# Third search aimed ahead of a norm, select in two parts, second tile's low values rounded earlier

## The edit

GpSimd aims the third search (tile 2) ahead of the norm of (3, 0) instead of behind it, and does the norm of (1, 6) behind the fourth round instead of the third. On VectorE, `select` is split behind its first, full-width operation; both norms are applied ahead of it, (2, 3) first, and the low rounding of (3, 0) stands between its two parts. `v_to_lo(1)` moves from behind the route of (3, 0), where it followed a wait for the sixth threshold, to directly behind the gate's product for tile 2; `apply_route` then stands ahead of that wait.

```diff
 # GpSimd
             rstd(2, 3)
+            aim(2)
             rstd(3, 0)
-            aim(2)
-            searches(2, 0, 1, 2)
+            searches(2, 0, 1, 2, 3)
             rstd(1, LEAD + 1)
-            searches(2, 3, 4, 5)
+            searches(2, 4, 5)
...
 # VectorE
             def select(t):
+                select_begun(t)
+                select_ended(t)
+
+            def select_begun(t):
                 h = t % 2
                 mag = mags[h]
                 ...
                 link(dve.scalar_tensor_tensor(out=masked[:, 0:I], in0=mag, scalar=thr[h], in1=mag,
                                               op0=ALU.is_le, op1=ALU.mult))
+
+            def select_ended(t):
+                h = t % 2
                 link(dve.max(cand8, masked[:, 0:I]))
                 ...
@@
             norm_stats(3, 0)
-            select(1)
+            norm_apply(2, 3)
             norm_apply(3, 0)
-            norm_apply(2, 3)
+            select_begun(1)
             x_to_lo(3, 0)
+            select_ended(1)
             mask(1)
             check(1)
             gated(2)
+            v_to_lo(1)
             add_ffn(1, LEAD)
             norm_stats(1, LEAD + 1)
             choose(number[3, 0])
             route(number[3, 0])
+            apply_route(number[3, 0])
             dve.wait_ge(thr_ready[0], rounds_before(2) + 5)
-            v_to_lo(1)
-            apply_route(number[3, 0])
-            dve.wait_ge(thr_ready[0], rounds_before(2) + 6)
             p_to_lo(number[3, 0])
```

## What the kernel has to compute

```python
x = x + 0.5 * ffn(layernorm(x))      # call 1
x = x + attn(layernorm(x))           # call 2
x = x + 0.5 * ffn(layernorm(x))      # call 3

def ffn(x):                          # 2048 rows of 512; 64 experts of rank 16
    scores = x @ Wr.T
    top_vals, top_idx = top_k(scores, 16)
    G = scatter(softmax(top_vals))
    h = einsum('nd,krd->nkr', x, A)
    return einsum('nkr,kdr->nd', h * G[:, :, None], B) * 2.0

def attn(x):
    s = silu(x @ w_gate.T)           # rows of 1376
    s = where(|s| among the 688 smallest of its row, 0, s)
    return (s * (x @ w_up.T)) @ w_down.T
```

## The kernel as it stood

| | |
|---|---|
| time, median of 3 | 705.01 us (704.41 to 706.15) |
| the profiled execution | 707.09 us, span 705.3 us |
| TensorE busy | 694.2 us (98%) |
| VectorE busy | 466.0 us (66%) |
| ScalarE busy | 359.0 us (51%) |
| GpSimd busy | 215.7 us (31%) |
| granted TensorE clock, mean | 1.0 |

### One profiled run, no edit

The page is one execution under the profiler, slowest core; times in us unless marked ns, Lnnn a source line. Parts: engine busy times, 40 slices in busy tenths (PEclk is TensorE's granted clock), DMA queues, the critical chain, the costliest instruction groups (busy, mean ns, idle before and its releaser), DMA issues.

```text
span 705.3 us, 10453 instructions
## 1 busy us (share of the span) xinstructions
PE 694.2 (98%) x3736; PEld 337.7 (48%) x3737; DVE 466.0 (66%) x952; ACT 359.0 (51%) x467; POOL 215.7 (31%) x545
## 2 busy tenths in 40 slices
PE   6999999999999999999999999999999999999998
PEld 4444444445444444544445444444444444444445
DVE  5989777776675566647666576566746665638853
ACT  5778887535445253463535535254453545676210
POOL 3122433513315142340523315142240424344000
DMA  8797404245334152541514324252341414223542
GB/s 324 204 277 193 73 15 77 46 96 105 72 72 90 45 87 60 87 90 43 105 30 102 75 60 90 42 102 46 84 78 31 86 30 102 31 57 71 87 90 76
DMA packets 171484, 62.30 MB, mean 88 GB/s; under 512 B 163136, under 2 KB 163520, under 8 KB 171424
## 3 DMA queue, kind: packets, MB, share of 16 engines
q1 hardware_dynamic: 171424, 61.56, 40.7%
HBM read 16.97 MB, written 4.19 MB: 30 GB/s over the span
## 4 chain that ended last, share of the span: by engine, by line
PE 81%; POOL 5%; issue 4%; ACT 4%; DVE 3%; DMA 2%; SPq 0%; DVEq 0%; POOLq 0%; ACTq 0%
PE ps L624 15%; PE ps L625 15%; PE ps L626 15%; PE ps L734 11%; PE ps L738 11%; PE ps L735 11%; ACT signs L978 3%; POOL small L543 2%; DMA mem<-w_a 1%; POOL small L540 1%; POOL small L539 1%; POOL small L541 1%; DMA mem<-mem 0%; DVE mem L1371 0%; DVE tops L1373 0%
## 5 line engine op out<-in xcount | busy, mean ns | idle before, releaser
L978 ACT ACTIVATE signs<-mem,small 128x1376 bf16<-128x1376 f32 x112 | 161.4, 1441 | 147.7 <-POOL small L543 128.8
L624 PE MATMUL ps<-w_a_hi,xt_f 128*128 128x512 f16 x248 | 94.0, 379 | 0.0
L626 PE MATMUL ps<-w_a_lo,xt_f 128*128 128x512 f16 x248 | 94.0, 379 | 0.0
L735 PE MATMUL ps<-w_b_lo,pt_hi 128*128 128x512 f16 x248 | 94.0, 379 | 0.0
L625 PE MATMUL ps<-w_a_hi,xt_f 128*128 128x512 f16 x248 | 94.0, 379 | 0.0
L734 PE MATMUL ps<-w_b_hi,pt_hi 128*128 128x512 f16 x248 | 94.0, 379 | 0.0
L624 PE MATMUL ps<-w_g_hi,xt 128*128 128x512 f16 (+1 forms) x192 | 68.5, 357 | 0.1
L626 PE MATMUL ps<-w_g_lo,xt 128*128 128x512 f16 (+1 forms) x192 | 68.5, 357 | 0.0
L625 PE MATMUL ps<-w_g_hi,xt 128*128 128x512 f16 (+1 forms) x192 | 68.5, 357 | 0.0
L626 PE MATMUL ps<-w_u_lo,xt 128*128 128x512 f16 (+1 forms) x192 | 68.5, 357 | 0.0
L625 PE MATMUL ps<-w_u_hi,xt 128*128 128x512 f16 (+1 forms) x192 | 68.5, 357 | 0.0
(11 more groups left out here) (151 smaller groups left out, 1225.2 us busy)
## 6 DMA issues: line engine op xcount, KB each, us to landing
x<-x SPq DMA_DIRECT2D x14, 256.0 KB, 2.9
out<-x SPq DMA_DIRECT2D x13, 256.0 KB, 2.3
mem<-w_g SPq DMA_DIRECT2D x4, 688.0 KB, 8.2
mem<-w_u SPq DMA_DIRECT2D x4, 688.0 KB, 6.5
mem<-w_d SPq DMA_DIRECT2D x5, 512.0 KB, 7.7
mem<-w_a SPq DMA_DIRECT2D x4, 512.0 KB, 6.8
mem<-w_b SPq DMA_DIRECT2D x4, 512.0 KB, 9.1
pt_hi<-p_hi SPq DMA_TRANSPOSE x32, 3.2
```

The source lines that it names most:

```text
L624: pe.matmul(dst, x_hi, w_hi, start=start, stop=False)
L626: return pe.matmul(dst, x_hi, w_lo, start=False, stop=stop)
L735: pe.matmul(dst, x_hi[:, c, :], lo[m.name][:, c, :], start=False, stop=False)
L978: act.activation(signs[:, :], mags[h], ACT.Sign, bias=thr[h], scale=-1.0, accum_out=bal[h]).then_inc(counted[h], 1)
```

## Measured

About level: a run takes 0.32% less time than it did.

| | before | after |
|---|---|---|
| median, first comparison, 8 runs each | 705.92 us | 703.62 us |
| ratio and its 95% interval | | 0.9968 (0.9958 to 0.9979) |
| profiled execution: its time, span | 707.09, 705.3 us | 702.41, 700.6 us |
| TensorE: first product of (1, 5) | 121.06 us | 118.27 us |
| from there to the first product of (3, 0) | 26.62 us | 24.83 us |

What follows compares the result with a forecast made beforehand. The prediction took TensorE to bound the kernel. 705.0 us less 1.6 for the one wait, plus 0.1 for a remainder, gave 703.5 us, range 702.5 to 705.1.

Steps and rivals of the forecast that it cites:

- One wait is the most there is to get, 1.6 us: TensorE's only wait after the start-up, for the transposed high half of the second tile's values; about 1.6 us at most returns.
- The 0.1 us that I had added for a remainder: Addition to the forecast time, 0.1 us, on top of 705.0 less 1.6.
- The wait hangs on the high rounding's place behind the third count: ScalarE rounds the second tile's values only behind the third count, at 135.56, though its check released them at 132.76 plus 0.06.
- The aim comes about 3 us earlier and the third count ends near 133: Third search: aim about 3 us earlier, third count ending near 133, rounding near 134.4, transfer near 138, ahead of TensorE at 138.9.
- GpSimd's stalls may come back in the search: A stall of up to 1.6 us may return in a search round under the first part of select or the mask.
- The low half is ready in time: Low half, rounded straight behind the gate's product, lands near 140; needed only about 4.8 us into the down product.
- The next product's transfer is issued near 142.7 with little slack: Product after the down product, reached at 146.1 instead of 147.68: transfer issued near 142.7 instead of 144.11, landing near 145.9.
- The time on the other side, 706.5 us through a late flag: Flag or routing slips further under GpSimd stalls; TensorE waits twice for about 1.5 us each, giving 706.5 us.

## Review

### Why the prediction was right, and where it was off

The main cause of the measured outcome is the one wait of TensorE between the start-up and the repeating part. Before, the high half of the second tile's masked values was rounded behind the third search's third count; its transposed copy landed late, and TensorE's first down product for that tile started 1.77 us behind its own pace. With GpSimd's earlier aim that count ends 2.3 us earlier, the copy lands 0.7 us ahead of TensorE and the wait is gone. The stretch from TensorE's first product of (1, 5) to its first of (3, 0) takes 24.83 us instead of 26.62, in both traces taken of the kernel after, and the 553.0 us behind it are unchanged to 0.11 us. The kernel took 703.62 us against 705.92 (0.9968, 0.9958 to 0.9979), and when it was timed again 703.64 against 705.46 (0.9972, 0.9962 to 0.9982), where 1.79 us is 0.9975. The wait, from the timelines of TensorE, kernel before:

```profile
121.06 0.38 PE L734 MATMUL ps<-w_b_hi,pt_hi 128*128 128x512 f16 x1
...
138.55 0.38 PE L626 MATMUL ps<-w_a_lo,xt_f 128*128 128x512 f16 x1
140.54 0.38 PE L734 MATMUL ps<-w_d_hi,mem 128*128 128x512 f16 x1 [1.61 <-DMA mem<-mem]
```

In the kernel after, the same two products start 0.22 us apart, at 135.76 and 135.98 us.

The forecast time, 703.5 us, lies 0.1 us from the measured 703.62, and that is in part luck. The forecast took 1.5 us off the 705.0 us of three runs. In the first comparison the kernel before took 0.9 us more than that and the gain came out 0.8 us larger, and the two nearly cancel; timed again, the gain was 1.8 us. I had given 14 in 100 to a gain of over 0.3% and 81 in 100 to a change within 0.3%. The first comparison lies just beyond that line (0.9968), the second just inside it (0.9972), and both intervals hold the line, so the runs don't decide between the two.

- **One wait is the most there is to get, 1.6 us.** The mechanism held; the term was mis-sized. I had taken the wait as the profile prints it. These 1.6 us count from the modelled end of the product before, 0.38 us behind its start, while back-to-back products start every 0.22 us. By starts, 138.55 plus 0.22 against 140.54, the wait was 1.77 us, and the stretch gave back 1.79. The Trainium skill, Perfetto Trace Analysis, section Tensor Engine Instruction, says that the end shown for a matmul is computed from its size and not observed; this trace agrees, since each product "ends" 0.16 us after the next has started. The 0.1 us that I had added for a remainder did not come.
- **The wait hangs on the high rounding's place behind the third count.** Right. With only that rounding put ahead of the count and the low rounding moved too, aim and norms as before, the down product waited for nothing and the kernel took 703.6 us (0.9978).
- **The aim comes about 3 us earlier and the third count ends near 133.** Right: from the start of (1, 5) the aim begins at 1.0 us instead of 4.3, and the count ends at 12.2 us instead of 14.5. In the clock of the trace before, that end is 133.3.
- **GpSimd's stalls may come back in the search.** Right: the first operation of the norm for (3, 0) fell from 1.54 to 0.32 us, and 1.60 us under the selection and 1.43 us under the mask took its place. The gain comes from where the aim stands more than from fewer stalls: with GpSimd's order changed alone, the norm still stalled for 1.48 us and the kernel took 703.65 us against 705.13 (0.9979), 1.63 us of the stretch; the missing 0.15 us was a wait for the low half. With VectorE's norms and the split select alone it was 704.22 us (0.9989) and 1.09 us.
- **What stalls GpSimd.** The selection and the mask each read two operands from SBUF. GpSimd's small operations, 0.19 to 0.34 us when free, took 1.42 to 1.62 us when they fell under one of these two, in one case 1.97 us. Under the maximum of the selection, with one such operand, they took 0.19 and 0.31 us. The Trainium skill, SBUF — State Buffer, section SBUF: two separate sides, says that of a VectorE operation with two SBUF inputs and a GpSimd operation that reads SBUF, the one that starts first holds the port they share for its whole length and blocks the other. The traces agree where the VectorE operation came first: in the kernel before, the selection ran from 122.90 to 124.55 us and the norm's operation from 123.06 to 124.60. The one of 1.97 us, in the kernel with the norms and the split `select` alone, is printed as starting 0.2 us ahead of the selection and still ended with it; that one does not fit by the printed starts.
- **The low half is ready in time.** Right for the change: it landed 3.4 us before it was wanted. But my prediction told it as an aside, and it is the next limit. With the high rounding ahead of the count and the low one left behind the fifth threshold (the account of the change calls it the sixth; counted with the aim as the first, the wait is for the fifth), the kernel took 704.95 us (1.0, 0.9989 to 1.0012): TensorE waited 1.9 us for the low half instead of 1.6 us for the high one. With the low rounding moved alone nothing came either (705.43 us, 1.0001), and VectorE stood 1.8 us waiting for the high half. Neither half is worth anything without the other. GpSimd's earlier aim brings both nearly in time, because the fifth threshold comes earlier with it; the low half was still 0.15 us late with that alone.
- **The next product's transfer is issued near 142.7 with little slack.** Right: 142.5 in the clock of the trace before. The transfer took 3.0 us and not the 3.2 I had taken, and landed 0.4 us before TensorE came to it; the low part landed 0.4 us ahead too, and TensorE did not wait for either. In the kernel without the earlier aim, with high and low rounding moved, the transfer was issued 1.0 us later, and TensorE waited 0.6 us there (0.48 us printed).
- **The time on the other side, 706.5 us through a late flag.** It did not come; the flag was written 2.3 us later against TensorE and still about 1.8 us before TensorE took it.

What the medians of the first comparison show beyond 1.79 us, another 0.5 us, lies inside its interval, and the second comparison showed 1.8 us. That the profiled spans differed by 4.7 us is mostly start-up: TensorE reached (1, 5) at 118.27 us in one trace of the kernel after and at 119.05 in the other.

### What to carry to other kernels

When one engine is busy 98% of the span, list its waits: their sum is the ceiling of a change in the order of the others' work, and starts compared with starts size a wait better than the idle time printed. Behind a wait for one half of an operand the other half stands in line, so look up when each lands before moving one; the cheapest move here was to let the long chain of small steps (aim, count, search) begin ahead of a norm that has slack. Compare two traces from a common instruction just ahead of the change: the whole spans mixed in 2.8 us that had nothing to do with it.

### What was not expected

The start-up differs from trace to trace by more than the change is worth. TensorE's first product of (1, 5) began between 118.25 and 121.06 us in eight traces, while nothing ahead of it was changed in any of them; the two traces of the kernel after alone are 0.78 us apart. The spans of 29 runs of the kernel before lie between 702.4 and 705.1 us, and its one trace, with 705.3 us, is at the slow end. Part is the loading of the weights: the second piece of `w_a` was squared from 7.97 us in the trace before and from 6.32 us in the first trace after. Part is TensorE's own pace. From the timelines of TensorE, kernel before:

```profile
14.72 0.59 PE L684 MATMUL ps<-w_a_hi,xt_f 128*128 128x512 f16 x1 [0.32 <-ACT w_a_hi L936]
15.10 0.63 PE L685 MATMUL ps<-w_a_hi,xt_f 128*128 128x512 f16 x1
15.53 0.63 PE L684 MATMUL ps<-w_a_hi,xt_f 128*128 128x512 f16 x1
```

and GpSimd's part alone:

```profile
14.69 0.38 PE L684 MATMUL ps<-w_a_hi,xt_f 128*128 128x512 f16 x1 [0.31 <-ACT w_a_hi L936]
14.90 0.38 PE L685 MATMUL ps<-w_a_hi,xt_f 128*128 128x512 f16 x1
15.12 0.38 PE L684 MATMUL ps<-w_a_hi,xt_f 128*128 128x512 f16 x1
```

The same products began at the same time and started every 0.43 us in one trace and every 0.22 us in the other: 512 columns in 0.43 us is the 1.2 GHz level, though the granted clock printed for 15 to 17 us is 1.00. The slower one reached (1, 5) 1.23 us later. Why TensorE was slow there stays open; no run was made for it.
